# Projecting x before mixing it, and loading the head weights already turned, in the preparation of a fused attention and feed-forward layer

### Which function is being tuned?

```python
W = weights[condition]                                   # 128 x 32 x 32
h = einsum('bct,bcd->bdt', x, W)                         # mix tokens within a sequence
q_c = rmsnorm(h @ w_qa, g_qa)                            # 192 columns
kv = h @ w_kva;  k_c, k_rope = kv[..., :64], kv[..., 64:]
k_c = rmsnorm(k_c, g_kva)
q = q_c @ w_qb;  kst = k_c @ w_kvb                       # 32 heads
# rope, scores, softmax, weighted values, then out @ w_o, residual,
# an adapter layer and a dequantised 512 x 512 layer, residual
```

### What does the change do?

- x is loaded already turned (features on partitions), split into high and low parts, projected, copied to SBUF, and the 320 projected columns are mixed by a matmul with the block-diagonal matrix.
- The norm gains and the query scaling are put on the normalised rows by VectorE; the head weights are no longer scaled on the chip.
- Head weights come already turned, one transfer for each group of four heads (and one for the output weights), so the turns on TensorE and their copies go.
- The order within a step changes on every engine. `copy_turned` of step i-2 now stands in ScalarE's step i, behind the copy of that step's first projected tile; it stood in step i-1 for that token pair before. `split_y` now prepares the next step.

```diff
@@ SyncE: order of a step
+            def load_x(n, j):
+                i = STEPS * n + j
+                wait_for(sp, y_hi_done, i - 1)
+                wait_for(sp, y_lo_done, i - 1)
+                sp.dma_start(x_in[j % 2][:, :, :], t["x_cols"][:, :, bass.ds(i * 2 * P, 2 * P)]).then_inc(x_loaded[j % 2], 16)
             def step(n, j):
-                load_x(n, j)
-                if j % 2 == 0:
-                    group(2 * n + j // 2, j // 2)
-                if not isinstance(n, int) or j >= 2:
-                    store(STEPS * n + j - 2)
-                if j % 2 == 0:
-                    output_rows(2 * n + j // 2, j // 2)
+                i = STEPS * n + j
+                if not (isinstance(n, int) and i == 0):
+                    load_x(n, j)
+                    if j % 2 == 0:
+                        group(2 * n + j // 2, j // 2)
+                if not isinstance(n, int) or i >= 2:
+                    store(i - 2)          # waits for zt_copied, i - 1
@@ TensorE
+            def project(i, j, tl):
+                if tl == 0:
+                    pe.wait_ge(y_hi_done, i + 1)
+                    pe.wait_ge(y_lo_done, i + 1)
+                    wait_for(pe, z_done, i - 1)
...
             def mix_tile(i, j, tl):
-                for k in range(KB):
-                    mm = pe.matmul(turn_ps[tl][:, k, :], x_in[j % 2][:, tl, k * P:(k + 1) * P], mix[j % 2][:, tl, :],
-                                   start=True, stop=True)
-                mm.then_inc(mixed, 1)
+                pe.wait_ge(z_copied, 2 * i + tl + 1)
+                pe.matmul(a_ps[j % 2][:, tl, 0:QA], mix[j % 2][:, tl, :], z_raw[:, tl, :], start=True, stop=True)\
+                    .then_inc(mixed, 1)
...
-                    turn_tokens(i - 1)
-                    turn_head(n, j, 0)
-                    project(i, 0)
-                    turn_head(n, j, 1)
-                    project(i, 1)
+                project(i, j, 0)
+                project(i, j, 1)
+                if later:
+                    fold(n, j)
+                mix_tile(i, j, 0)
+                mix_tile(i, j, 1)
+                if later:
+                    turn_tokens(i - 1)
@@ ScalarE: order of a step
+                if at(1):
+                    norms(i - 1, (j - 1) % 2)
+                copy_raw(i, j, 0)         # waits for projected
+                if at(2):
+                    copy_turned(i - 2)    # then_inc zt_copied
+                copy_raw(i, j, 1)
+                if at(1) and j % 2 == 1:
+                    rope_high(2 * n + j // 2, j // 2, n)
+                if not (isinstance(n, int) and i == NS - 1):
+                    split_y(n + (j + 1) // STEPS, (j + 1) % STEPS)   # waits for x_loaded
                 if at(1):
+                    split_out(i - 1)
+                if at(2) and j % 2 == 0:
+                    split_fold(2 * n + j // 2 - 1)
@@ VectorE
+            def scale(i, parity):
                 wait_for(dve, z_turned, i)
+                wait_for(dve, z_stored, 64 * i)
+                dve.wait_ge(inv_done, i + 1)
+                for tl in range(2):
+                    for k, (c, m) in enumerate([(0, QR), (QR, KVR)]):
+                        nc.vector.scalar_tensor_tensor(z[:, tl, c:c + m], a_ps[parity][:, tl, c:c + m], inv[:, tl, k:k + 1],
+                                                       gain[:, c:c + m], ALU.mult, ALU.mult)
...
+                if at(1):
+                    key_parts(i - 1, (j - 1) % 2)
+                    invert(i - 1)
+                    scale(i - 1, (j - 1) % 2)
+                if not (isinstance(n, int) and i == NS - 1):
+                    split_y(n + (j + 1) // STEPS, (j + 1) % STEPS)
+                if at(1):
+                    out_low(i - 1)
```

More of the change, by code:

```diff
@@ L56, in prepare @@
 def prepare(nc, t, w, scratch):
-    FJ = [(0, P), (P, QR1), (QR, P)]
+    FJ = [0, P, QR]
     NS = NT // 2
     STEPS = 4
-    QC, KC = 4 * QK, 4 * (ND + VD)
+    QN = QR + QR1
+    ROPE, KEY, VAL, UP = 4 * QN, 4 * QN + 512, 4 * QN + 768, 4 * QN + 1024
     FOLD = NH * RD
@@ L73, in prepare @@
         ident = sb("ident_p", [P, P])
-        q0 = [sb(f"q0{i}", [P, QC]) for i in range(2)]
-        q1 = [sb(f"q1{i}", [P, QC]) for i in range(2)]
-        kv = [sb(f"kv{i}", [P, 2, ND + VD]) for i in range(2)]
+        up = [sb(f"up{i}", [P, UP]) for i in range(2)]
         wo = [sb(f"wo{i}", [P, 4, D]) for i in range(2)]
[L79 to L82, removed]
+        gain = sb("gain", [P, QR + KVR])
         wa_raw = sb("wa_raw", [P, KB, QA])
@@ L89, in prepare @@
         rope_tab = sb("rope_tab", [P, 2, RD])
-        x_in = [sb(f"x_in{i}", [P, 2, D]) for i in range(2)]
+        x_in = [sb(f"x_in{i}", [P, KB, 2 * P]) for i in range(2)]
         mix = [sb(f"mix{i}", [P, 2, P]) for i in range(2)]
-        y_hi1, y_lo1 = sb("y_hi1", [P, KB, P], F32R), sb("y_lo1", [P, KB, P], F32R)
-        y_of = lambda half: w["q_split"][:, 2 * half:2 * half + 2, :].rearrange("p a (b n) -> p (a b) n", n=P)
-        y_hi, y_lo = [y_of(0), y_hi1], [y_of(1), y_lo1]
+        y_hi = [w["q_split"], sb("y_hi1", [P, KB, 2 * P], F32R)]
+        y_lo = [sb(f"y_lo{i}", [P, KB, 2 * P], F32R) for i in range(2)]
+        z_raw = sb("z_raw", [P, 2, QA])
         z = sb("z", [P, 2, QA])
+        squares = [wa_raw[:, tl, :] for tl in range(2)]
         sumsq = sb("sumsq", [P, 2, 2])
@@ L102, in prepare @@
         zt = sb("zt", [P, 3, 2, P])
-        turn_ps = [ps(f"turn_ps{i}", [P, KB, P]) for i in range(2)]
-        a_ps = [ps(f"a_ps{i}", [P, D]) for i in range(2)]
+        a_ps = [ps(f"a_ps{i}", [P, 2, D]) for i in range(2)]
         z_ps = ps("z_ps", [P, 2, 4, P])
@@ L110, in prepare @@
         wa_in = sem("wa_in")
+        ident_in = sem("ident_in")
         tab_in = sem("tab_in")
-        gains_in = sem("gains_in")
-        group_in = [sem(f"group_in{i}") for i in range(2)]
+        gain_in = sem("gain_in")
+        up_in = [sem(f"up_in{i}") for i in range(2)]
         wo_in = [sem(f"wo_in{i}") for i in range(2)]
-        gs_done = sem("gs_done")
-        q0_scaled = sem("q0_scaled")
-        qkv_scaled = sem("qkv_scaled")
+        gain_done = sem("gain_done")
         rope_hi = sem("rope_hi")
         rope_done = sem("rope_done")
-        turned = sem("turned")
-        turn_copied = sem("turn_copied")
         folded = sem("folded")
@@ L135, in prepare @@
         projected = sem("projected")
+        z_copied = sem("z_copied")
+        mixed = sem("mixed")
         squares_done = sem("squares_done")
@@ L155, in run, with group_of @@
                 step(0, j)
-            with eng.Fori(1, NS // STEPS) as n:
+            with eng.Fori(1, NS // STEPS - 1) as n:
                 for j in range(STEPS):
                     step(n, j)
-        def heads_of(n, j):
+            for j in range(STEPS):
+                step(NS // STEPS - 1, j)
+        def group_of(n, j):
             return 2 * n + (j - 1) // 2, (j - 1) // 2 % 2, 2 * ((j - 1) % 2)
@@ L166, in group @@
             def group(g, gp):
-                wait_for(sp, turned, 4 * (g - 1))
+                wait_for(sp, folded, 2 * (g - 1))
                 wait_for(sp, rope_done, g - 1)
[L169 to L179, removed]
+                sp.dma_start(up[gp][:, :].unsqueeze(1), t["up_rows"][:, bass.ds(g, 1), :]).then_inc(up_in[gp], 16)
+                sp.dma_start(wo[gp][:, :, :].rearrange("p h n -> p (h n)").unsqueeze(1), t["wo_rows"][:, bass.ds(g, 1), :])\
                     .then_inc(wo_in[gp], 16)
@@ L218, in _ @@
[L218 to L221, removed]
-            group(0, 0)
[L223 to L228, removed]
+                i = STEPS * n + j
@@ new lines, in step @@
+                if not (isinstance(n, int) and i == 0):
[4 more added lines that the diff above has]
+                    store(i - 2)
+            load_x(0, 0)
+            sp.dma_start(cond[:, :], t["itok_B_0_15"].rearrange("(a b) -> a b", a=1)).then_inc(const_in, 16)
+            sp.dma_start(cond_w[:, :, :], t["cond_rows"]).then_inc(const_in, 16)
+            sp.dma_start(gain[:, :], t["gain_rows"]).then_inc(gain_in, 16)
@@ L229, in _ @@
+            sp.dma_start(rope_tab[:, :, :], t["rope_tokens"]).then_inc(tab_in, 16)
+            group(0, 0)
+            sp.dma_start(ident[:, :], t["identity"]).then_inc(ident_in, 16)
+            run(sp, step)
             sp.wait_ge(z_stored, 64 * (NS - 2))
@@ L246, in _ @@
             pool.wait_ge(mix_zero, 2)
-            pool.wait_ge(const_in, 80)
+            pool.wait_ge(const_in, 32)
             def step(n, j):
@@ L263, in _ @@
         def _(pe):
+            def project(i, j, tl):
[3 more added lines that the diff above has]
+                    wait_for(pe, z_done, i - 1)
+                rows = slice(tl * P, (tl + 1) * P)
+                out, hi, lo = a_ps[j % 2][:, tl, 0:QA], y_hi[j % 2], y_lo[j % 2]
+                for k in range(KB):
+                    if isinstance(i, int) and i == 0 and tl == 0:
+                        pe.wait_ge(wa_hi_done, k + 1)
```

(233 more changed lines are left out.)

102 lines of the change are left out of this document (15 added, 87 removed).

### What does the profiler show before the change?

The page is one execution under the profiler, slowest core; times in us unless marked ns, Lnnn a source line. Parts: engine busy times, 40 slices in busy tenths (PEclk is TensorE's granted clock), DMA queues, the critical chain, the costliest instruction groups (busy, mean ns, idle before and its releaser), DMA issues.

```text
span 1133.2 us, 24909 instructions
## 1 busy us (share of the span) xinstructions
PE 1085.6 (96%) x8096; PEld 902.0 (80%) x8096; DVE 689.6 (61%) x1119; ACT 456.1 (40%) x902; POOL 271.3 (24%) x414
## 2 busy tenths in 40 slices
PE   5999986899999999999999999999999998999998
PEld 5888876687788888788888888887888776777877
DVE  2455544666667666676765767656676675455554
ACT  4888763333333333233333333333333334233442
POOL 2212102422222222223322222322222323122220
PEclk9999988899999999999999999999999999999999
DMA  7777722223232232321323122232322326256654
GB/s 205 222 212 236 229 69 64 78 63 92 54 95 83 54 99 65 95 79 53 95 63 100 53 85 83 65 99 54 95 83 54 100 50 193 114 153 176 189 171 144
DMA packets 91340, 123.70 MB, mean 109 GB/s; under 512 B 26907, under 2 KB 44962, under 8 KB 91174
## 3 DMA queue, kind: packets, MB, share of 16 engines
q1 hardware_dynamic: 81766, 105.66, 32.5%
q10 hardware_dynamic: 9536, 17.57, 5.0%
HBM read 64.44 MB, written 25.17 MB: 79 GB/s over the span
## 4 chain that ended last, share of the span: by engine, by line
PE 74%; SPq 4%; DVE 2%; DMA 2%; issue 2%; POOL 1%; ACT 1%; DVEq 0%; POOLq 0%; ACTq 0%
PE o_ps L1198 11%; PE o_ps L1200 10%; PE o_ps L1199 10%; PE s_ps L1166 5%; PE bank L1146 5%; PE bank L1148 5%; PE bank L1147 5%; PE bank L1149 5%; PE bank L1150 5%; PE bank L1183 3%; PE s_ps L684 3%; SPq L1030 2%; PE s_ps L685 2%; PE s_ps L686 2%; PE bank L659 1%
## 5 line engine op out<-in xcount | busy, mean ns | idle before, releaser
L1401 POOL TENSOR_TENSOR rot<-rot_a,rot_b 128x512 f32<-128x512 f32 x128 | 193.1, 1519 | 581.8 <-DVE rot_b L1458 581.8
L1198 PE MATMUL o_ps<-n_hi,c_hi 128*128 128x512 f32 x512 | 210.2, 411 | 4.0 <-DVE c_lo L1498 4.0
L1200 PE MATMUL o_ps<-n_hi,c_lo 128*128 128x512 f32 x512 | 203.4, 397 | 0.0
L1199 PE MATMUL o_ps<-n_lo,c_hi 128*128 128x512 f32 x512 | 203.1, 397 | 0.0
L1498 DVE TENSOR_TENSOR c_lo<-bank,c_hi 128x1024 fp32r<-128x1024 f32 x64 | 78.3, 1224 | 151.3 <-ACT c_hi L1345 151.3
L1146 PE MATMUL bank<-q_split,w_hi 128*128 128x256 f32 x512 | 146.4, 286 | 3.0 <-PEq L69 3.0
L1148 PE MATMUL bank<-q_split,w_hi 128*128 128x256 f32 x512 | 146.1, 285 | 0.0
L1147 PE MATMUL bank<-q_split,w_lo 128*128 128x256 f32 x512 | 146.1, 285 | 0.0
L1149 PE MATMUL bank<-q_split,w 128*128 128x256 f32 x512 | 145.9, 285 | 0.0
L1150 PE MATMUL bank<-q_split,w 128*128 128x256 f32 x512 | 145.8, 285 | 0.0
L1198 PEld LDWEIGHTS o_ps<-n_hi,c_hi 128*128 128x128 f32 x512 | 96.9, 189 | 49.1 <-issue 30.6
(11 more groups left out here) (168 smaller groups left out, 1889.6 us busy)
## 6 DMA issues: line engine op xcount, KB each, us to landing
heads<-rot SPq DMA_DIRECT2D x512, 64.0 KB, 2.0
x_in<-in_x SPq DMA_DIRECT2D x16, 512.0 KB, 6.1
wo<-in_L_attn_w_o SPq DMA_DIRECT2D x8, 1024.0 KB, 5.5
x_res<-in_x SPq DMA_DIRECT2D x16, 512.0 KB, 4.2
s_x<-x_out SPq DMA_DIRECT2D x16, 512.0 KB, 3.2
out<-heads ACTq DMA_DIRECT2D x32, 256.0 KB, 3.4
rot<-s_x ACTq DMA_DIRECT2D x28, 256.0 KB, 3.2
n_lo<-s_lora_bf SPq DMA_DIRECT2D x100, 64.0 KB, 2.8
```

What stands on the lines that cost most here:

```text
L1198: pe.matmul(o_ps[:, tl, :], c_hi[:, j, toks], w["n_hi"][:, n, :], start=(n == 0), stop=False)
L1199: pe.matmul(o_ps[:, tl, :], c_hi[:, j, toks], w["n_lo"][:, n, :], start=False, stop=False)
L1200: mm = pe.matmul(o_ps[:, tl, :], c_lo[:, j, toks], w["n_hi"][:, n, :], start=False, stop=(n == 15))
L1401: nc.gpsimd.tensor_tensor(rot[:, :, g, :], rot_a[g % 2][:, :, :], rot_b[g % 2][:, :, :], ALU.add).then_inc(rope_added, 1)
```

### How long did it take before?

| what | value |
|---|---|
| time, median of 3 | 1133.42 us (1133.32 to 1134.76) |
| the profiled execution: its time, its span | 1135.3 us, 1133.2 us |
| TensorE busy over the span | 1085.6 us (96%) |
| first and last mix matmul of the preparation | 8.4 and 146.4 us |
| first projection matmul of two steps in a row | 61.06 and 69.68 us |
| first matmul of the attention stage in the chain that ended last | 162.68 us |
| busy in 100 to 110 us: TensorE, VectorE, ScalarE, GpSimd | 10.00, 5.33, 7.99, 1.80 us |
| DMA in 100 to 110 us | share 0.67, 220 GB/s |

### What did the forecast say?

TensorE was taken to bound the preparation before, a loop through the load of x after. At 13.3 us a step it adds 61 us, less some 13, about +46: 1179 us, range 1154 to 1204, chance of slower 0.91.

### Faster or slower?

Slower: a run takes 5.7% more time than it did.

The changed kernel takes 1197.65 us (median of 4, 1197.07 to 1198.93) against 1133.37 us for the kernel before: a ratio of 1.0566, with a 95% interval of 1.0550 to 1.0583. It is slower by 64.3 us.

The account below looks back on a forecast made before the run.

Parts of the forecast that it names:

- TensorE bound the kernel before: In the preparation, about 160 of 1133 us: TensorE binds, steps follow every 8.6 us, almost without a gap.
- about 1.3 us a step, 21 us in all, off TensorE: Fewer mix matmuls and no head turns in the preparation: 1.3 us less TensorE work a step, 21 us in 16 steps.
- the case that no loop binds: Loads and stores take far less, TensorE's 7.3 us a step binds, time 1112 us; chance of faster 0.07.
- The loop as predicted: From one step's projection to the next: 12.9 to 15.3 us against 8.6, binding 13 steps; at 13.3 adds 61 us.
- the store's issues: SyncE issuing the store within a step: 3.2 us, perhaps 2.4 if the third doesn't stall.
- The splits: High and low split of 1024 columns of x after it lands: about 1.1 and 1.2 us.
- the copies: Two ScalarE copies behind the first tile's projection: estimated 1.3 us.
- The load of x: From issue to landing 6.1 us before the change, here perhaps 4.5 to 5, since the weights go ahead of it.
- the gaps between engines: Time lost between engines along one step: some 0.5 us.
- the projection: First tile's projection on TensorE at the start of a step: 1.85 us.
- TensorE's clock: TensorE idle for nearly half the preparation, so its granted clock may fall and lengthen the projection; no size given.
- a shorter start and the first steps' smaller TensorE work: At the start of the preparation: some 13 us taken off the added time.

### Why the change made the kernel slower, and where the prediction held

**The cause: the order of transfers on one queue and of copies on one engine made the load of x wait for the work of the step before it.** SyncE issues the load of x for the next step behind the store of an older one; that store waits for a ScalarE copy, which the change put behind the copy of the current step's first projected tile; and the next projection waits for that load and its two splits. Moving only the load of x ahead of the store brought 1197.65 us down to 1151.15; moving only the copy, to 1154.28; both, to 1125.32, which is faster than the 1134.88 us of the kernel before, measured beside it. With a second buffer for the normalised rows added, which takes the landing of the store out of the step, the kernel took 1111.45 us against 1134.52.

**That TensorE bound the kernel before** was right: 98% busy in the middle of the stage. The prediction took a step as 8.6 us, from one pair; steps alternate between 8.6 and 9.1 and last 8.9 on average. **That the change takes about 1.3 us a step, 21 us in all, off TensorE** was about right, and the work does turn into time once no loop is left: with both moves and the second buffer TensorE is busy in every microsecond from 40 to 120, at 7.3 us a step, 1.6 less than before, and the kernel is 23 us faster. For the case that no loop binds the prediction gave 1112 us, and this kernel took 1111.45. That is in part luck: of the 24.7 us by which attention starts earlier, 13 steps give 20.5, the earlier start 7.8, and the longer end of the stage takes 3.6 back.

**The loop as predicted** ran from a step's projection over two copies, the store's issues, the load of x and its splits to the next projection: 12.9 to 15.3 us a step, 13.3 as the likeliest. It measured 13.6 over 13 steps, so its cost, predicted at 61 us, was 62. Its terms did not all hold. The splits (1.1 and 1.2 us) and the copies (1.3, measured 1.1) did; the store's issues took 2.5 us, near the shorter of the two figures, 2.4 and 3.2. The load of x landed after 4.0 us, sooner than the 4.5 to 5 assumed; the gaps between engines came to 0.2 us beside what these links include, not 0.5; and the projection took 3.4 to 3.6 us in the step read, not 1.85. These errors have opposite signs, so that the sum came so close is in part luck; the path itself is shown by the runs that moved the load and the copy.

**The projection's 3.6 us is TensorE's clock**, which the prediction named and left out of the sum. TensorE idles 2.7 to 3.4 us ahead of the projections from step 3 on (counted from 0), the granted clock falls from 1.00 to a mean of 0.79, and most first tiles' matmuls start 0.267 us apart, the 1.2 GHz level, not 0.146. With transposes added only to keep TensorE busy the granted clock was 1.00 and the time 1187.04 us: that gave back 10.6 us of the 64. With both moves, and nothing added, the clock is back at 0.95. So the low clock is a consequence of the loop, not the cause. The Trainium skill's page "TensorE: Matmul & The Clock Gate", section "HAM oscillation — how this bites in real kernels", tells of a kernel whose wait for each tile's data sends the array back to half rate, so that every tile starts cold; the trace agrees, with 11 of the 13 steps from step 3 on starting their projection at the low level.

**What failed in the prediction is the sum's two ends**, where most of the 18.65 us between the predicted 1179 and the measured 1197.65 lie. It took off some 13 us for a shorter start and the first steps' smaller TensorE work; step 2's projection started only 7.8 us earlier (26.52 against 34.31). And it had no term for the end of the stage, which grew from 12.8 to 22.2 us. There the last two stores follow one another through the single buffer of normalised rows: the last scaling waits until the store of the step before has landed, then come the turn, the copy and the last store's issue, and attention starts behind it. Because the change stores a step later, two such rounds and no longer one stand behind the last step's work. Timeline of the changed kernel there (start us, us, engine, line, operation, idle before it and what ended it):

```profile
217.53 0.59 SPq L171 DMA_DIRECT2D s_k_t<-zt  x1
219.60 1.13 DVE L436 SCALAR_TENSOR_TENSOR z<-a_ps,inv,gain 128x192 f32<-128x192 f32 x4 [3.88 <-DMA s_k_t<-zt]
...
220.98 1.54 PE L255 MATMUL z_ps<-ident_p,z 128*128 128x128 f32 x6 [4.79 <-DVE z L439]
...
222.56 0.81 ACT L333 ACTIVATE zt<-z_ps 128x768 f32<-128x768 f32 x1 [5.17 <-PE z_ps L255]
...
224.87 0.58 SPq L171 DMA_DIRECT2D s_k_t<-zt  x1
226.06 0.55 PE L1042 MATMUL bank<-q_split,w_hi 128*128 128x256 f32 x1 [3.54 <-PEq L64]
```

Each line waits for the one above; for the last, attention's first matmul, that is read from the order alone. With 5 us for the start, 9 for the end and 1 for the loop the difference is named but for some 3 us, of which 2 are the rounding of the prediction's own sum (61 less 13 is 48, and it said 46). That the end grew for this reason is shown only in part. With the load and the copy moved it took 17.9 us, some 1.4 of these 4.3 us because the last step's first tile was back at the full clock (1.83 us against 3.27); with the second buffer as well it took 16.4. So with both moves made the single buffer accounts for only 1.5 us, and 3.6 us over the 12.8 stay open.

**The largest wait of the stage was not the one that set the step.** VectorE's scaling waits 90 us in all for the store, more than ScalarE does for x (66 us). Moving the load of x ahead took 46.5 us off without touching the store; had the store's landing bound, it would have taken nothing. It seems to have become the limit only then, with steps of 10.3 us.

### What carries over to other kernels?

When a change moves work between steps, follow each queue and each engine in its program order and close the loop: what does the next step's load stand behind, and what does that wait for? Work taken off the busiest engine is worth nothing while a load that could have been issued a step earlier stands behind a store that waits for this step's result. Price the start and the end of a stage by themselves; they do not scale with the step. Before you take a transfer's median into a sum, sort its landings by what stands ahead of them on the queue.

### What did the runs show of the hardware that was not expected?

How long the same load of x takes depended on what SyncE had issued just ahead of it, and the median hid that. In the kernel before, every second load of x stands directly behind 1 MB of output weights and landed after 6.1 to 6.6 us; the others landed after 3.3 to 3.8 (twelve loads between 30 and 130 us). Timeline of the kernel before; the load at 56.09 landed after 3.8 us, the one at 66.80 after 6.1:

```profile
55.35 0.52 SPq L197 DMA_DIRECT2D s_k_t<-zt  x1
56.09 0.41 SPq L185 DMA_DIRECT2D x_in<-in_x  x1
...
66.17 0.41 SPq L179 DMA_DIRECT2D wo<-in_L_attn_w_o  x1
66.80 0.41 SPq L185 DMA_DIRECT2D x_in<-in_x  x1
```

In the changed kernel the weights come right behind x, and seven loads between 30 and 120 us all landed after 3.9 to 4.1 us. With both moves and the weights put behind the store, so that 2 MB stand directly ahead of every second load of x, those took 7.9 to 8.9 us and the others 4.0 to 4.6. So the 6.1 us, from which the prediction judged the load's term, hold only for loads right behind the weights.

The Trainium skill's page "DMA: Bandwidth & Descriptors", section "Anatomy of one DMA — SWDGE (gpsimd) path", gives about 2.0 us of fixed cost beside the bytes, fitted on another issuing engine's path. The stores of 64 to 128 KB in the changed kernel, issued by SyncE, landed in a median of 1.7 to 2.0 us, at or a little under that fixed cost alone, and in up to 6.0 us in the run with both moves, where one stood behind the weights.
